# Splitting the first expert's weights in the last shared block, and moving the wait for the output stores

### What is the reference?

```python
router = xf @ gate_w.T
top_p, top_i = jax.lax.top_k(jax.nn.softmax(router, axis=1), TOPK)
combine = zeros((n, E)).at[arange(n)[:, None], top_i].set(top_p)
h = silu(einsum('nc,efc->enf', xf, expert_fc1)) * einsum('nc,efc->enf', xf, expert_fc2)
y = einsum('ne,enc->nc', combine, einsum('enf,ecf->enc', h, expert_proj))
shared = silu(xf @ shared_fc1.T) * (xf @ shared_fc2.T) @ shared_proj.T
out = x + y + sigmoid(xf @ shared_gate_w.T) * shared
```

### What was edited?

The split weights of both stages share two buffers (`w_hi`, `w_lo`, of the shared stage's size); the expert stage's smaller split tiles lie in the rest of them, and its `y` and `silu` in `big`. The first expert's three parts are split in steps 5, 6 and 7 of the last shared block, over the pieces of shared weights that step 3 and earlier have finished with. SyncE no longer waits for the stores at the end of the shared stage; GpSimd waits for them in the expert stage, after its first gather.

```diff
+EARLY = -(-EW // PIECE) + 2
 # shared stage
-        w_hi, w_lo = sb("s_hi", [P, KS, PIECE], F32R), sb("s_lo", [P, KS, PIECE], F32R)
+        w_hi, w_lo = [keep[n][:].rearrange("p (k w) -> p k w", k=KS) for n in ("w_hi", "w_lo")]
...
                 blocks(sp, body)
-                for s in s_ost:
-                    sp.wait_ge(s, 16 * NBLK)
...
+                def first_w(ii, p, i):
+                    act.wait_ge(keep["s_first"], 16)
+                    act.wait_ge(s_pj, blk(ii, p, KS, EARLY - 1))
+                    w = slice(*PARTS[i])
+                    act.activation(keep["w_hi"][:, w], keep["big"][:, w], ACT.Copy).then_inc(keep["s_whi"][i], 1)
...
                             piece(m + 2)
+                        if nxt is None and 0 <= m - EARLY < len(PARTS):
+                            first_w(ii, p, m - EARLY)
...
+                def first_w(ii, p, i):
+                    dve.wait_ge(keep["s_whi"][i], 1)
+                    w = slice(*PARTS[i])
+                    v.tensor_tensor(keep["w_lo"][:, w], keep["big"][:, w], keep["w_hi"][:, w].bitcast(F32), ALU.subtract)\
+                     .then_inc(keep["s_wlo"][i], 1)
...
+                        if nxt is None and 0 <= m - EARLY < len(PARTS):
+                            first_w(ii, p, m - EARLY)
 # expert stage
-        w_hi, w_lo = sb("e_hi", [P, RING * EW], F32R), sb("e_lo", [P, RING * EW], F32R)
+        w_hi, w_lo = keep["w_hi"], keep["w_lo"]
...
-        xT_hi = [sb(f"xgT_hi{i}", [P, KD, P], F32R) for i in two]
-        xT_lo = [sb(f"xgT_lo{i}", [P, KD, P], F32R) for i in two]
-        silu = [sb(f"e_silu{i}", [P, FE]) for i in two]
+        xT_hi = [rest(0, KD * P).rearrange("p (c t) -> p c t", c=KD) for _ in two]
+        xT_lo = [rest(1, KD * P).rearrange("p (c t) -> p c t", c=KD) for _ in two]
+        silu = [keep["big"][:, 2 * D + i * FE:2 * D + (i + 1) * FE] for i in two]
...
-        y = [sb(f"e_y{i}", [P, D]) for i in two]
+        y = [keep["big"][:, i * D:(i + 1) * D] for i in two]
...
                 gather(1, 0)
+                for s in keep["s_ost"]:
+                    pool.wait_ge(s, 16 * NBLK)
                 tiles(pool, body)
...
-                first_w(0)
                 split_x(0, 0)
-                first_w(1)
                 gate(0, 0)
                 split_x(0, 1)
-                first_w(2)
                 split_w(1, [0])
                 tiles(act, body)
...
-                first_w(0)
                 split_x(0, 0)
-                first_w(1)
                 split_x(0, 1)
                 weigh(0, 0)
-                first_w(2)
                 split_w(1, [0])
                 tiles(dve, body)
```

More of the change, by code:

```diff
@@ L883, in stage_shared @@
         h_lo = [sb(f"hs_lo{i}", [P, BLK], F32R) for i in range(2)]
-        x1 = [sb(f"x1s{i}", [P, D]) for i in range(UNITS)]
+        x1 = keep["x1s"]
         gcol = sb("gcol", [P, UNITS])
@@ L917, in stage_shared @@
         s_x1 = [sem(f"s2_x1_loaded{i}") for i in range(UNITS)]
-        s_ost = [sem(f"s2_out_stored{i}") for i in range(UNITS)]
+        s_ost = keep["s_ost"]
         PREFIX_READ = 22
@@ L1292, in stage_experts, with rest @@
         raw = sb("e_raw", [P, 2 * EW])
-        w_hi, w_lo = sb("e_hi", [P, RING * EW], F32R), sb("e_lo", [P, RING * EW], F32R)
+        w_hi, w_lo = keep["w_hi"], keep["w_lo"]
+        left = [RING * EW, RING * EW]
+        def rest(n, count):
+            left[n] += count
+            return (w_hi, w_lo)[n][:, left[n] - count:left[n]]
         ident, table = keep["ident"], keep["table"]
@@ L1299, in stage_experts @@
         xg = keep["rows"]
-        xT_hi = [sb(f"xgT_hi{i}", [P, KD, P], F32R) for i in two]
-        xT_lo = [sb(f"xgT_lo{i}", [P, KD, P], F32R) for i in two]
-        silu = [sb(f"e_silu{i}", [P, FE]) for i in two]
+        xT_hi = [rest(0, KD * P).rearrange("p (c t) -> p c t", c=KD) for _ in two]
+        xT_lo = [rest(1, KD * P).rearrange("p (c t) -> p c t", c=KD) for _ in two]
+        silu = [keep["big"][:, 2 * D + i * FE:2 * D + (i + 1) * FE] for i in two]
         h = [sb(f"e_h{i}", [P, KE * P]) for i in two]
-        hT_hi = [sb(f"e_hT_hi{i}", [P, KE, P], F32R) for i in two]
-        hT_lo = [sb(f"e_hT_lo{i}", [P, KE, P], F32R) for i in two]
-        y = [sb(f"e_y{i}", [P, D]) for i in two]
+        hT_hi = [rest(0, KE * P).rearrange("p (c t) -> p c t", c=KE) for _ in two]
+        hT_lo = [rest(1, KE * P).rearrange("p (c t) -> p c t", c=KE) for _ in two]
+        y = [keep["big"][:, i * D:(i + 1) * D] for i in two]
         ps = [ctx.enter_context(nc.psum_tensor(f"pu{i}", [P, 512], F32)) for i in range(8)]
@@ L1311, in stage_experts @@
         s_wraw = [sem(f"expert_part_loaded{i}") for i in range(3)]
-        s_whi = [sem(f"expert_part_hi{i}") for i in range(3)]
-        s_wlo = [sem(f"expert_part_lo{i}") for i in range(3)]
+        s_whi, s_wlo = keep["s_whi"], keep["s_wlo"]
         s_issue = sem("e_dma_issued")
@@ L1405, in _ @@
             def _(act):
[L1406 to L1410, removed]
                 def split_w(e, parts=range(3)):
@@ L1521, in _ @@
                 flat = table[:].rearrange("p t w -> p (t w)")
[L1523 to L1526, removed]
                 def split_w(e, parts=range(3)):
@@ L1597, in build @@
         stage_attention(nc, a, keep)
+        for name in ("w_hi", "w_lo"):
+            keep[name] = sb(f"s2_{name}", [P, KS * PIECE], F32R)
+        keep["x1s"] = [sb(f"x1s{i}", [P, D]) for i in range(UNITS)]
+        keep["s_ost"] = [sem(f"s2_out_stored{i}") for i in range(UNITS)]
+        keep["s_whi"], keep["s_wlo"] = [[sem(f"expert_part_{n}{i}") for i in range(3)] for n in ("hi", "lo")]
         for name in ("expert", "fresh"):
```

### Where does the old version spend its time?

The page is one execution under the profiler, slowest core; times in us unless marked ns, Lnnn a source line. Parts: engine busy times, 40 slices in busy tenths (PEclk is TensorE's granted clock), DMA queues, the critical chain, the costliest instruction groups (busy, mean ns, idle before and its releaser), DMA issues. The chain is left out here.

```text
span 1920.2 us, 35090 instructions
## 1 busy us (share of the span) xinstructions
PE 1850.2 (96%) x12124; PEld 1554.9 (81%) x12125; DVE 852.0 (44%) x1458; ACT 586.6 (31%) x1059; POOL 514.9 (27%) x611
## 2 busy tenths in 40 slices
PE   7899999999999879999999999999989999999997
PEld 5778787777877658888888888888879999999996
DVE  5675867758677746422122121212142333332321
ACT  4343434344343433111111111111133333333322
POOL 2350432405224000055500000000014444454442
PEclk9999999999999989999999999999999999999999
DMA  5022222222221433102010110102044555544443
GB/s 176 24 68 64 82 67 64 63 69 76 66 70 52 136 108 124 66 1 67 1 68 2 65 43 23 66 1 113 1 159 94 120 123 123 123 82 81 77 78 45
DMA packets 75474, 140.44 MB, mean 73 GB/s; under 512 B 16770, under 2 KB 25858, under 8 KB 75234
## 3 DMA queue, kind: packets, MB, share of 16 engines
q1 hardware_dynamic: 57378, 101.52, 16.1%
q0 software_dynamic: 17984, 37.38, 10.9%
HBM read 86.10 MB, written 52.83 MB: 72 GB/s over the span
## 5 line engine op out<-in xcount | busy, mean ns | idle before, releaser
L1071 PE MATMUL pt<-xb_hi,s_hi 128*128 128x512 f32 x704 | 275.3, 391 | 6.9 <-DVE s_lo L1230 6.9
L1072 PE MATMUL pt<-xb_lo,s_hi 128*128 128x512 f32 x704 | 274.9, 391 | 0.0
L1073 PE MATMUL pt<-xb_hi,s_lo 128*128 128x512 f32 x704 | 274.7, 390 | 0.0
L1246 DVE TENSOR_TENSOR hidden<-hidden,pt 128x512 f32<-128x512 f32 x88 | 60.5, 687 | 451.0 <-ACT hidden L1017 450.9
L1017 ACT ACTIVATE hidden<-pt 128x512 f32<-128x512 f32 x88 | 52.6, 598 | 509.8 <-PE pt L1073 509.8
L1458 PE MATMUL pu<-e_hi,xgT_hi 128*128 (+1 forms) x568 | 190.6, 336 | 3.1 <-DVE xgT_lo L1538 3.1
L1460 PE MATMUL pu<-e_hi,xgT_lo 128*128 (+1 forms) x568 | 183.6, 323 | 0.0
L1459 PE MATMUL pu<-e_lo,xgT_hi 128*128 (+1 forms) x568 | 183.2, 323 | 0.0
L1071 PEld LDWEIGHTS pt<-xb_hi,s_hi 128*128 128x128 f32 x704 | 132.7, 189 | 34.7 <-issue 7.1
L1553 DVE TENSOR_TENSOR e_hT_lo<-pu,e_hT_hi 128x384 fp32r<-128x384 f32 x71 | 39.5, 556 | 261.6 <-ACT e_hT_hi L1435 261.6
L1073 PEld LDWEIGHTS pt<-xb_hi,s_lo 128*128 128x128 f32 x704 | 132.8, 189 | 27.6
(11 more groups left out here) (228 smaller groups left out, 3930.2 us busy)
## 6 DMA issues: line engine op xcount, KB each, us to landing
e_raw<-in_expert_w SPq DMA_DIRECT2D x14, 704.0 KB, 5.1
big<-in_shared_w SPq DMA_DIRECT2D x11, 768.0 KB, 4.2
x<-in_x SPq DMA_DIRECT2D x32, 256.0 KB, 3.8
x_rows<-x SPq DMA_DIRECT2D x32, 256.0 KB, 2.0
xf_rows<-xf SPq DMA_DIRECT2D x64, 128.0 KB, 2.5
xf_T<-xfT SPq DMA_DIRECT2D x32, 256.0 KB, 3.1
rows<-xf_T SPq DMA_DIRECT2D x32, 256.0 KB, 4.0
x1s<-x_rows SPq DMA_DIRECT2D x32, 256.0 KB, 4.9
```

The costliest lines, as they stand in the source:

```text
L1071: pe.matmul(out, lh, rh, start=first, stop=False)
L1072: pe.matmul(out, lh, rl, start=False, stop=False)
L1073: return pe.matmul(out, ll, rh, start=False, stop=last)
L1246: v.tensor_tensor(hid[j][:], hid[j][:], F2[j][:], ALU.mult).then_inc(s_h, 1)
```

### How long did it take before?

| quantity | value |
|---|---|
| median time | 1921.39 us |
| profiled execution: its own time, its span | 1922.03 us, 1920.2 us |
| TensorE busy | 1850.2 us (96%) |
| VectorE, ScalarE, GpSimd busy | 852.0, 586.6, 514.9 us |
| mean granted TensorE clock | 0.988 |
| VectorE gate product (L1246): executions, idle before them in total | 88, 451.0 us |
| last shared matmul begins, lasts | 1415.87, 0.39 us |
| split of tile 0: ScalarE L1423, VectorE L1538 | 0.58, 0.68 us |
| output stores `out<-x1s`: median from issue to landing | 2.0 us |

### Did it help?

Change in run time: -0.38%.

| quantity | before | after |
|---|---|---|
| median time, 7 runs each | 1921.49 us | 1914.65 us |
| ratio after/before, 95% interval | | 0.9962 (0.9953 to 0.9972) |
| profiled execution: its own time, its span | 1922.03, 1920.2 us | 1911.47, 1909.7 us |
| last shared matmul to first `fc`, starts | 7.52 us | 4.09 us |
| last shared matmul to first copy of `y`, starts | 20.74 us | 18.17 us |

A forecast was written before the change was run, and what follows sets the result against it. The prediction took TensorE to bound both stages, leaving only the hole of about 7 us between them and the first matmuls behind it: 2.0 + 1.7 + 1.6 = 5.3 us, time 1916.1 us, range 1914.3 to 1918.6.

The forecast's parts named there:

- The moved splits cost nothing: Last shared block: ScalarE idles 6.18 us a step, VectorE about 5.1; a part costs 1.38 and 1.62 us, so no cost.
- The rival in which the splits land on the chain through the gate: Last shared block: three splits, 9 us, fall outside idle time, giving about 1925 us; chance of slower 0.03.
- First gain: Boundary between the stages: without the wait for the stores' landing, the expert stage begins near 1417.6, not 1419.65; 2.0 us.
- Second gain: Expert stage's first tile: the weights' splits leave the 3.06 us between transpose and first `fc`; about 1.7 us.
- Third gain: First matmuls behind the hole: with gaps near 1.3 us the clock stays up (65%), gaining another 1.6 us.
- The fallback of the prediction: Boundary between the stages: if the clock drops, only the 3.7 us of the first two gains are left.
- Everything behind is TensorE-bound and keeps its pace: Expert stage behind its first matmuls: TensorE bounds it, so its pace stays unchanged and adds nothing to the 5.3 us.

### Why was the prediction right in direction and too small?

The forecast was 1916.1 us, 5.3 us faster, from three terms at the boundary between the shared and the expert stage, with a range of 1914.3 to 1918.6. Measured were 1914.65 us and a ratio of 0.9962, which puts the time at 1914.1 us from the 1921.39 us of before, just under the range. The main cause of the measured gain is two effects of about equal size: the shorter hole between the stages, 2.6 us up to the first copy of `y`, and a quicker expert stage, 2.5 to 2.7 us, from the new places of the buffers. A trace of each kernel in which the shared stage starts at the same 691.6 us gives the sum: 6.0 us of span = 0.7 in the shared stage + 2.65 at the boundary + 2.69 behind it. The 0.7 is not put down to the change: it arises where the shared stage begins, at half clock for 4.82 us in the one trace and 3.31 us in the other, ahead of all that the moves touch. The stage took 724.2 us in the kernel before and 724.1 us with the new placement alone, but also 723.5 us in a kernel that differed from the one before only in where `y` and `silu` of the expert stage lie.

**The moved splits cost nothing.** Right. ScalarE's idle time in a step of the last shared block fell from 6.18 to 4.91 us and the steps kept their 8.16 us. GpSimd's wait for the stores was free too: going by their median landing time, they had landed over 10 us before its first adding store. The rival in which the splits land on the chain through the gate did not happen.

**First gain, no wait for the stores where the engines meet between the stages: 2.0 us forecast.** Right in mechanism. TensorE's idling there went from 3.39 to 1.59 us, 1.8 us. With only the store wait put back on SyncE it was 3.33 us again.

**Second gain, the weights' splits ahead of the first tile: 1.7 us forecast.** Right. The idling between transpose and first `fc` went from 3.06 to 1.48 us, 1.6 us; with only the early split undone it was 3.12 us. The first `fc` therefore came 3.43 us nearer to the last shared matmul (4.09 against 7.52 us), where 3.7 were forecast.

**Third gain, a clock that stays up: 1.6 us forecast with a chance of 65%.** This step failed, and turned round: it cost 0.8 us. The prediction took two gaps near 1.3 us, in place of 3.39 and 3.06, for short enough to keep the clock up. Across the gaps of 1.59 and 1.48 us, with 0.63 us of transposes between them, the granted clock fell to 0.50 of full, the 1.2 GHz level, as it had before. The Trainium skill ("TensorE: Matmul & The Clock Gate", "What's actually happening") says that the array's clock is set at either of two rates by how busy it has been recently; the 0.50 and 1.00 of these stretches agree. Whether one gap of this length alone would leave the clock up was not tried. The half-clock stretch lasted the same 6.8 us in both traces of either kernel, and it began 3.4 to 3.5 us after the start of the last shared matmul in the changed kernel, 4.2 us in the kernel before. But the first `fc` now comes 0.6 to 0.7 us behind its beginning instead of 3.3 us, so that 6.2 and 6.1 us of it fall on matmuls where 3.5 did. The second `fc` and the four transposes ahead of it took 3.5 us instead of 2.3, 1.2 us more; 0.4 us came back up to the first copy of `y`, over half of it from a shorter wait in front of the first projection. Of the 3.43 us at the first `fc`, 2.6 were left there. The fallback of the prediction, that all of the shortened gaps' 3.7 us stay if the clock drops, missed this: with half clock as long as before, an earlier `fc` runs more of its matmuls in it.

**"Everything behind is TensorE-bound and keeps its pace."** This step failed as well, the other way, by about as much (2.5 us against 2.4). TensorE-bound it is, but the pace of its matmuls changed. With the placement alone, both moves undone, the kernel took 1917.89 us, ratio 0.9984 (0.9975 to 0.9993); from the first copy of `y` to the end it needed 480.66 us, against 483.59 and 482.94 us in two traces of the kernel before. All five traces with the whole new placement lie at 480.5 to 481.0; by the means the gain is 2.5 us. The gain sits in the projections: their matmuls follow at 0.230 us instead of 0.2337, 0.04 us a tile over some 70 tiles. The prediction put the new places of the buffers at nothing and gave no reason. Which buffer does it is open, and so is how: moving `y` and `silu` alone left the pace at 0.2336 us, moving the projection's stationary operand right behind the weights, near its new place, gave 0.2329 us, each in one run.

**What was chance.** The first pair of traces differ by 10.5 us. 4.5 of them arise before the shared stage, in code that both kernels share: 1.8 us stood there by 642 us, the rest came where the clock dipped in one execution and not in the other. The second trace of the changed kernel started its shared stage at 691.6 us like the kernel before. In that second series the ratio was 0.9968 (0.9958 to 0.9978), 6.1 us. The parts that repeat, 2.6 and 2.5 to 2.7 us, make 5.1 to 5.3 us, inside that interval and just below the first series' 5.4 to 9.0; what makes the rest of the first series' 7.3 us was not traced run by run. That 5.1 to 5.3 us agree with the forecast 5.3 is luck: the clock took 0.8 us where 1.6 were to be gained, and the pace of the expert stage, put at nothing, gave 2.5.

### What carries over to other kernels?

A change that moves buffers is not only a change of when things run: in a stage that TensorE bounds, time its matmuls again, and run the new placement by itself before the gain is put down to the schedule. A hole on TensorE is priced at the first point where the clock is full again, not at its own end; two gaps near 1.5 us with little work between them cost the clock here as two gaps above 3 us had, and the matmuls that then came sooner ran in the half-clock stretch that the idle time had filled before. And before two traces are compared stage by stage, compare the stages that the change cannot have touched: 4.5 us of a 10.5 us difference lay there.

### What did the runs show of the hardware?

Matmuls with 512 columns at a granted clock of 1.00 followed at 0.2337 us with one placement of the buffers and at 0.230 us with the other, repeated over two and five traces; instructions, order and sizes were the same. The last six of the nine matmuls of a projection showed it (1.397 against 1.362 us on the average of 63 tiles), the first three did not. The Trainium skill ("TensorE: Matmul & The Clock Gate", "Step-by-step: what each phase is for") states that loading the next weights does not take read bandwidth from the running matmul, as each has its own read port of SBUF. No run here shows such a contention, and none rules it out; the measurement says only that the place of the operands or of their neighbours matters by 1.6% here.

In all nine traces the granted clock fell to 0.50 between the stages, 3.2 to 4.2 us after the last shared matmul began, whether TensorE's gaps were 3.39 and 3.06 us or 1.59 and 1.48 us. It stayed there 6.8 us in eight traces and 10.2 us in one, a kernel whose hole was that of the kernel before (7.50 us). The part of it behind the start of the first `fc` was 3.4 to 4.3 us in six traces and 6.1 to 6.2 us in three: twice because the first `fc` came early, once because the stretch was long.
